# Eight rounds of attention and experts written out in a row, with waits for constant values

**Trace summary.** One profiled execution on the slowest core, in us unless ns is written; L12 is line 12 of the kernel. 1 busy time (PEld: TensorE's weight loads), 2 busy tenths in 40 slices (PEclk: granted clock), 3 DMA queues, 4 the chain that ended last, 5 costly groups with the idle time before them and its releaser, 6 DMA issues. The chain is left out here.

```text
span 2244.4 us, 56314 instructions
## 1 busy us (share of the span) xinstructions
PE 2068.5 (92%) x17544; PEld 1260.2 (56%) x17544; DVE 1694.1 (75%) x3186; ACT 1541.1 (69%) x3258; POOL 682.8 (30%) x638
## 2 busy tenths in 40 slices
PE   6938999999999999899999999999999999999537
PEld 4524566566656665565656665566566655666125
DVE  5447987878878887688878887788788887786453
ACT  3403778677787788577878778678877887877501
POOL 3066423133303231142303320323123321323663
PEclk9966999999999999899999999899999999999869
DMA  5794210022112211121102211221112211000544
GB/s 184 260 136 35 52 40 16 13 48 46 31 31 47 46 36 30 24 46 36 49 19 43 45 36 30 44 45 37 31 27 42 41 50 31 20 17 14 156 128 154
DMA packets 104327, 124.47 MB, mean 55 GB/s; under 512 B 44818, under 2 KB 80148, under 8 KB 102500
## 3 DMA queue, kind: packets, MB, share of 16 engines
q1 hardware_dynamic: 94948, 101.56, 20.4%
q0 software_dynamic: 9088, 19.22, 3.4%
HBM read 80.30 MB, written 39.92 MB: 54 GB/s over the span
## 5 line engine op out<-in xcount | busy, mean ns | idle before, releaser
L1259 DVE TENSOR_REDUCE part<-bank 128x1 f32<-128x512 f32 (+3 forms) x2304 | 1359.0, 641 | 343.3 <-PE bank L964 256.8
L816 ACT ACTIVATE zone<-bank 128x512 f32<-128x512 f32 (+3 forms) x2304 | 1154.8, 571 | 447.8 <-PE bank L986 259.4
L964 PE MATMUL bank<-k_op,q_op 48*128 48x512 f32 (+3 forms) x2304 | 844.8, 494 | 24.9 <-DMA k_op<-qk_d 15.6
L986 PE MATMUL bank<-q_op,k_op 50*128 50x512 f32 (+3 forms) x2304 | 821.3, 477 | 33.8 <-DMA q_op<-rows 18.5
L1016 PE MATMUL bank<-zone,v_op 128*17 128x512 f32 (+3 forms) x4608 | 570.9, 569 | 4.0 <-ACT zone L816 3.9
L986 PEld LDWEIGHTS bank<-q_op,k_op 50*128 50x128 f32 x2304 | 356.5, 188 | 274.1 <-issue 143.0
L964 PEld LDWEIGHTS bank<-k_op,q_op 48*128 48x128 f32 x2304 | 361.9, 191 | 216.8 <-issue 90.7
L719 POOL TENSOR_TENSOR tanh<-tanh,zone 128x512 f32<-128x512 f32 x160 | 205.1, 1282 | 889.5 <-ACT tanh L837 889.2
L1048 PE MATMUL bank<-slab_xt,w_sb 64*128 64x256 f32 x2560 | 403.6, 384 | 0.3 <-ACT slab_xt L846 0.3
L1062 PE MATMUL bank<-w_sb,zone 64*128 64x256 f32 x2560 | 393.9, 380 | 0.9 <-POOL zone L721 0.9
L1062 PEld LDWEIGHTS bank<-w_sb,zone 64*128 64x128 f32 x2560 | 287.4, 187 | 29.9 <-issue 6.4
(11 more groups left out here) (121 smaller groups left out, 1294.7 us busy)
## 6 DMA issues: line engine op xcount, KB each, us to landing
qk_d<-zone SPq DMA_DIRECT2D x16, 1024.0 KB, 5.4
q_op<-qk_d SPq DMA_DIRECT2D x48, 256.0 KB, 6.1
k_op<-qk_d SPq DMA_DIRECT2D x48, 256.0 KB, 6.2
y_d<-y_sb SPq DMA_DIRECT2D x40, 256.0 KB, 2.1
zone<-in_x SPq DMA_DIRECT2D x16, 512.0 KB, 6.9
w_sb<-in_w SPq DMA_DIRECT2D x32, 256.0 KB
w_sb<-in_w SPq DMA_DIRECT2D x8, 1024.0 KB
xn_d<-zone SPq DMA_DIRECT2D x8, 512.0 KB, 8.6
```

The costliest lines, as they stand in the source:

```text
L816: s.activation(prob[:, k % P_SLOTS, off:], bank[plan.bank[x]][:, 0:CH - off], ACT.Exp).then_inc(s_done, 1)
L964: last = t.matmul(o[:, 0:w], q_[own, i * P:(i + 1) * P], km[own, j * CH:j * CH + w], start=True, stop=True)
L986: last = t.matmul(o[:, 0:CH - off], k_[own, b * P:(b + 1) * P], q[own, c * CH + off:(c + 1) * CH], start=True, stop=True)
L1259: v.tensor_reduce(part[:, h, i, j:j + 1], bank[plan.bank[x]][:, 0:w], AX.X, ALU.max).then_inc(m_free, 1)
```

**Timings so far.**

| | value |
|---|---|
| time, median of 3 runs | 2249.14 us (2245.2 to 2253.01) |
| profiled execution, its own time | 2246.16 us |
| profiled execution, span | 2244.4 us |
| instructions in the span | 56314 |
| TensorE matmuls busy | 2068.5 us (92%), 17544 matmuls |
| TensorE weight loads busy | 1260.2 us (56%) |
| VectorE busy | 1694.1 us (75%) |
| ScalarE busy | 1541.1 us (69%) |
| GpSimd busy | 682.8 us (30%) |
| instruction queues (q8 and q14) | 3.69 MB in 291 packets, 0.8% of 16 DMA engines |

**Task.**

```python
xn = layernorm(x)                          # x: 1 x 4096 x 256
q, k, v = split_heads(xn @ wqkv.T)         # 16 heads of 16
a = softmax(q @ k.T / 4 + causal_mask) @ v
attn = merge_heads(a) @ wo.T
scores = softmax(xn @ wg)                  # 8 experts, top 2, capacity 1280 each
h = silu(slots[e] @ w1[e].T + b1[e])       # per expert e, hidden size 1024
y = h @ w2[e] + b2[e]
out = x + attn + layernorm(xn + sum(gate * y[pos])) * gamma + beta
```

**Change tried.** The hardware loop is gone: each engine's program contains all eight rounds one after the other, and every wait names a constant, so that the registers and their additions go. The start values and the leads that the registers needed go too. TensorE no longer waits at a round's end, and round_done no longer exists: the sync engine waits for the counts of finished M, S and expert steps instead, GpSimd's copy of v for the V steps of the round before last.

```diff
 class Waits:
-    def __init__(self, engine, sem, per_round, start=0, wait=None, per_pass=None, lead=0):
-        self.wait = wait or engine.wait_ge
-        self.engine, self.sem, self.at = engine, sem, start
...
-        engine.reg_mov(self.reg, start)
-        self.waited = False
+    def __init__(self, engine, sem, wait=None):
+        self.wait, self.sem, self.at = wait or engine.wait_ge, sem, 0
 
     def reach(self, value):
-        if value > self.at or not self.waited:
-            self.move(max(value, self.at))
-            self.waited = True
-            self.wait(self.sem, self.reg)
-
-    def move(self, value):
-        if value != self.at:
-            assert value > self.at, (self.sem.name, value, self.at)
-            self.engine.reg_add(self.reg, self.reg, value - self.at)
+        if value > self.at:
             self.at = value
...
+            self.wait(self.sem, value)
...
-def rounds(engine, one, waits):
-    one(0, 0, 0, FIRST)
-    for w in waits:
-        w.begin_loop()
-    with engine.Fori(0, ROUNDS // 2 - 1) as n:
-        one(2 * n + 1, n, 1, PLAN)
-        one(2 * n + 2, n + 1, 2, PLAN)
-        for w in waits:
-            w.end_pass()
-    one(ROUNDS - 1, ROUNDS // 2 - 1, 1, LAST)
+def rounds(one):
+    for r in range(ROUNDS):
+        one(r, FIRST if r == 0 else LAST if r == ROUNDS - 1 else PLAN)
...
             def sp_round(r, plan):
...
-                sp.wait_ge(round_done, r + 1)
-                if nth > 0:
-                    sp.sem_inc(idle, 1)
+                if r > 0:
+                    sp.wait_ge(m_ready, r * N_M)
+                    sp.wait_ge(s_ready, r * N_S)
+                    sp.wait_ge(f_ready, r * N_F)
                     sp.wait_ge(f_dve, r * SLABS)
-                sp.sem_inc(idle, 1)
...
             def v_operand(r, par):
-                wait(round_done, r)
+                if r > 1:
+                    wait(pv_done, P_SLOTS // GROUP + (r - 1) * N_V)
...
             def pe_round(r, plan):
...
-                pe.wait_ge(o_used, 2 + r * NC + NC)
-                pe.wait_ge(f_ready, r * N_F + N_F)
-                pe.sem_inc(round_done, 1)
```

More of the change, by code:

```diff
@@ L182 @@
 N_M, N_S, N_V, N_ROW = len(M_AT), len(S_AT), len(V_AT), 2 * NC
-LEAD_M = TPC * LEAD * (LEAD + 1)
 def finished(x):
@@ L223, in free_at @@
     return "D", nth * SLABS + x[1] + 1
-Y_STORES = (SLABS + 1) // 2, SLABS // 2
 CONSTS2 = 5 + 2 + 3 + 1 + E + 6
@@ L398, in build @@
         qk_load, w_load = [sem(f"qk_load{i}") for i in range(2)], [sem(f"w_load{i}") for i in range(2)]
-        v_ready, b1h_ready, round_done = sem("v_ready"), sem("b1h_ready"), sem("round_done")
+        v_ready, b1h_ready = sem("v_ready"), sem("b1h_ready")
         m_ready, m_free, s_ready, s_done = sem("m_ready"), sem("m_free"), sem("s_ready"), sem("s_done")
@@ L510, in load_ao, with sp_round @@
                     sp.dma_start(dst[i % 2], src[:, i * BT:(i + 1) * BT, :]).then_inc(b_load[i % 2], 16)
-            def sp_round(r, half, nth, plan):
-                par = nth % 2
+            def sp_round(r, plan):
+                half, par = divmod(r, 2)
                 last = plan is LAST
                 due = [] if last else loads(r + 1, 1 - par)
-                sp.wait_ge(round_done, r + 1)
-                if nth > 0:
-                    sp.sem_inc(idle, 1)
+                if r > 0:
+                    sp.wait_ge(m_ready, r * N_M)
+                    sp.wait_ge(s_ready, r * N_S)
+                    sp.wait_ge(f_ready, r * N_F)
                     sp.wait_ge(f_dve, r * SLABS)
-                sp.sem_inc(idle, 1)
                 if last:
@@ L532, in sp_round @@
                         c = x[1]
-                        rows_out.reach(row_count(x, nth, plan))
+                        rows_out.reach(row_count(x, r, plan))
                         for s in range(2):
@@ L547, in sp_round @@
                         f = x[1]
-                        buf = (nth * SLABS + f) % 2
-                        slabs_out.reach(nth * SLABS + f + 1)
+                        buf = (r * SLABS + f) % 2
+                        slabs_out.reach(r * SLABS + f + 1)
                         sp.sem_inc(idle, 1)
@@ L566, in _ @@
             sp.wait_ge(pos_ready, 1)
-            rows_out = Waits(sp, row_free, N_ROW, lead=LEAD)
-            slabs_out = Waits(sp, f_dve, SLABS)
-            rounds(sp, sp_round, (rows_out, slabs_out))
+            rows_out = Waits(sp, row_free)
+            slabs_out = Waits(sp, f_dve)
+            rounds(sp_round)
             def store_back(i, par):
@@ L696, in gather, with pool_round @@
                                          ).then_inc(slab_dma, 16)
-            def pool_round(r, half, nth, plan):
-                par = nth % 2
-                if nth > 0:
+            def pool_round(r, plan):
+                half, par = divmod(r, 2)
+                if r > 0:
                     half_bias(half, par)
@@ L706, in pool_round @@
                         f = x[1]
-                        turned_slabs.reach(nth * N_F + ITEM_AT[x] + 1)
+                        turned_slabs.reach(r * N_F + ITEM_AT[x] + 1)
                         if f + 1 < SLABS:
@@ L710, in pool_round @@
                         else:
-                            slabs_in.reach(32 * (nth * SLABS + SLABS))
+                            slabs_in.reach(32 * (r * SLABS + SLABS))
                             gather(r + 1, 0, True)
@@ L716, in pool_round @@
                         c8 = 4 * h + 2 * w
-                        halves.reach(nth * N_H + m + 1)
-                        z = hid[(nth * SLABS + f) % 2][:, c8:c8 + 2, :].rearrange("p c t -> p (c t)")
+                        halves.reach(r * N_H + m + 1)
+                        z = hid[(r * SLABS + f) % 2][:, c8:c8 + 2, :].rearrange("p c t -> p (c t)")
                         g.tensor_tensor(tanh[:, m % 2], tanh[:, m % 2], z, ALU.mult).then_inc(gated, 1)
-                        gates.reach(nth * N_H + m + 1)
+                        gates.reach(r * N_H + m + 1)
                         g.tensor_tensor(z, tanh[:, m % 2], z, ALU.add).then_inc(hid_done, 1)
             gather(0, 0, True)
[L724 to L728, removed]
+            turned_slabs = Waits(pool, f_ready, wait=wait)
+            slabs_in = Waits(pool, slab_dma, wait=wait)
+            halves = Waits(pool, g_act, wait=wait)
+            gates = Waits(pool, gated, wait=wait)
+            rounds(pool_round)
             wait(slab_dma, 32 * (ROUNDS * SLABS + 1))
@@ L804, in _, with act_round @@
                 act.wait_ge(split_store[i], 32 * (NC // 2 + 1))
-            def act_round(r, half, nth, plan):
-                par = nth % 2
+            def act_round(r, plan):
+                half, par = divmod(r, 2)
                 for x in plan.steps:
@@ L812, in act_round @@
                         off = max(0, b - TPC * c) * P
-                        scores.reach(nth * N_S + k + 1)
+                        scores.reach(r * N_S + k + 1)
                         if k % GROUP == 0:
-                            slots.reach(nth * N_V + k // GROUP + 1)
+                            slots.reach(r * N_V + k // GROUP + 1)
                         s.activation(prob[:, k % P_SLOTS, off:], bank[plan.bank[x]][:, 0:CH - off],
@@ L819, in act_round @@
                         c = x[1]
-                        sums.reach(P_SLOTS // GROUP + nth * N_V + V_AT[x] + 1)
-                        o_bufs.reach(nth * NC + c + 1)
+                        sums.reach(P_SLOTS // GROUP + r * N_V + V_AT[x] + 1)
+                        o_bufs.reach(r * NC + c + 1)
                         s.activation(o_sb[:, c % 2], v_bank[:, :], ACT.Copy).then_inc(o_ready, 1)
@@ L825, in act_round @@
                         m = hidden_at(f, w, h)
-                        hidden.reach(nth * N_F + ITEM_AT["H", f, w] + 1)
+                        hidden.reach(r * N_F + ITEM_AT["H", f, w] + 1)
                         if f == 0 and w == 0 and h == 0:
                             act.wait_ge(b1h_ready, r + 1)
-                        tanhs.reach(nth * N_H + m + 1)
+                        tanhs.reach(r * N_H + m + 1)
                         z = bank[plan.bank["H", f, w, h]]
@@ L832, in act_round @@
                             c8 = 4 * h + 2 * w + v
-                            s.activation(hid[(nth * SLABS + f) % 2][:, c8, :], z[:, v * D:(v + 1) * D], ACT.Identity,
+                            s.activation(hid[(r * SLABS + f) % 2][:, c8, :], z[:, v * D:(v + 1) * D], ACT.Identity,
                                          bias=b1h_sb[par][:, c8:c8 + 1], scale=0.5)
@@ L840, in act_round @@
                     elif x[0] == "X":
-                        hidden.reach(nth * N_F + ITEM_AT[x] + 1)
+                        hidden.reach(r * N_F + ITEM_AT[x] + 1)
                         z = bank[plan.bank[x]]
@@ L850, in _ @@
             act.sem_inc(o_ready, 1)
[L851 to L857, removed]
+            scores = Waits(act, s_ready)
+            slots = Waits(act, pv_done)
```

(128 more changed lines are left out.)

10 lines of the change are left out of this document (removed).

**Effect.** Change in run time: -1.7%.

The kernel after takes 2213.32 us (median of 4 runs, 2207.24 to 2216.49) against 2247.45 us before (4 runs). The ratio is 0.9828, with a 95% interval of 0.9801 to 0.9855: faster by 34 us. The profiled execution took 2215.14 us, its span is 2213.4 us.

A forecast was written before the change was run, and what follows sets the result against it. TensorE was taken to bound all eight rounds; about 20 us from the loop's returns, 1 to 3 from waits at a round's end and 3 from register additions, together about 25 of 2249, gave 2223 us, between 2198 and 2238.

The forecast's parts named there:

- The loop's returns: TensorE's two jumps back to the loop's head: gaps of 10.9 us together, with low clock behind them about 20 us saved.
- The waits at a round's end: TensorE's waits for its own work at the end of each round: removing them saves 1 to 3 us over eight rounds.
- The register additions: The addition before each wait, mostly hidden because TensorE's queue runs ahead: removing them saves 3 us, with an open end.
- The reset of waits at a loop's head: Resetting the waits at the loop's head: counted within the 3 us for register additions, no size of its own.
- late fetching of the longer code: Straight code fetched too late: four more gaps than removed, 10 us each, about 2290 us; chance of slower 0.04.

**Why the prediction came out in total but not in its parts.**

The main cause of the measured 34 us is that TensorE no longer stops for long at the borders between rounds, and that its clock hardly falls behind those stops any more: 32.5 us of the 34.4 us that the trace of the new kernel is ahead at the end of the rounds were gained at the seven borders. From shortly before round 1 into round 7 TensorE is idle for 17.6 us less and its same matmuls are busy for 15.8 us less. In the trace of the kernel before, the granted clock was at half rate (1.2 instead of 2.4 GHz) for 47.8 us between the end of round 0 and the end of round 7, after the change for 3.4 us.

The parts of the forecast, one by one:

- **The loop's returns stop TensorE for about 11 us and cost about 20 us with the low clock.** The two borders with a return (between rounds 2 and 3 and between 4 and 5) gained 12.6 and 9.7 us, 22.3 in all, so the place and the size there were right. The step that failed is the one from there to the jump: "written out, the code has no jump, so about 20 us go". With the loop alone written out, those two borders still lost 4.2 and 5.8 us against the final kernel, so the trace gives the jump 12.3 us there; over all seven borders the difference is 8 us, since that execution lost more than the kernel before at the first and the last of them. The medians give 18.4 us (2252.09 to 2233.65; interval of the ratio 0.9833 to 0.9949). The stop itself is shown to be TensorE's own branch: it took 5.2 and 4.0 us when it returned and 0.083 us when it fell through, and writing out TensorE alone brought 2233.94 us, the same as writing out every engine. With every engine but TensorE written out, the stops were still there, at 4.5 us the longest, and the time was 2242.82 us. The Trainium skill, "Runtime: NRT & Kernel Launch", section "Instruction fetch mechanics", says that prefetch is purely sequential and a taken branch to a page that isn't held must first fetch it. The trace agrees with that, in that only returning branches stalled, and only those over about 9,800 TensorE instructions: the returns of a loop of about 175 took 0.21 and 0.24 us. The fetch itself was not isolated here.
- **The waits at a round's end: 1 to 3 us.** Put back alone, as constants, they cost nothing that can be seen (2211.95 us). With the raise behind them that told other engines of the round's end it was 2217.27 us, with an interval that meets that of the new kernel, and 0.3 us at each of six borders in the trace, 1.8 us in all. So the size was right, but it belongs to the raise: it shares one instruction with the waits, which runs only when TensorE's last transposes have ended, and the next matmul stands behind it.
- **The register additions: 3 us.** All six looped rounds, away from their borders, differ by 0.8 us between the traces, so there they were hidden even more than forecast. An addition before every wait of the new kernel gave 2219.59 us, with an interval that meets that of the new kernel, so a cost of some us is not excluded.
- **The reset of waits at a loop's head "is within that".** This is the term that was mis-sized. The reset makes the first wait on each semaphore ask for everything of the round before; without waits and raise at a round's end, TensorE then stops for 0.6 to 1.4 us at every second border, where at three of the four the trace names VectorE's last normalization as what it waits for. Kept as constants, with nothing else of the old loop, these waits gave 2221.95 us against 2213.32 us, with intervals that just meet (from 0.9850, and up to 0.9855). Together with the register additions they gave 2226.62 us, clear of the new kernel (from 0.9864). I had not read the condition in the class of waits as a wait that delays anything.
- **Low clock at borders without a return.** The forecast had it only behind the returns. The trace of the kernel before also has it behind gaps of 0.69 and 0.81 us at the border of rounds 0 and 1, and of 0.45 and 0.64 us at that of 3 and 4; the change gained 3.5 and 3.7 us at these two.

The forecast of 2223 us was 10 us too high, within its range. What it left out, the stops at the reset borders with their low clock, is larger than that: between writing the loop out and the final kernel lie 24 us at the seven borders of the trace, and 20 us by the medians. It came near partly by luck, because it gave the whole of the two return borders to the jump. So roughly half of the gain is the loop's return (18 us by the medians; the interval with TensorE alone written out allows 11 to 27 us), and the rest is the looser waits, the missing raise and the missing additions together. With the loop written out and the registers kept, taking away the waits and the raise at a round's end, with the sync engine and GpSimd released by other counts, made no difference clear of the intervals (ratio 0.9880 against 0.9891). How that rest divides stays open, since the chance of low clock behind a gap moves single executions by as much as the parts differ. The strongest way to the other side, late fetching of the longer code, did not appear: the new kernel's list of waits has no gap of TensorE without a releaser between 300 and 1900 us.

**What to carry to other kernels.**

On a saturated TensorE, look at the borders of the loop first: stops of half a microsecond can cost several through the clock that falls behind them (with the registers kept, gaps of 0.44 and 0.65 us at one border went with 5.6 us lost). A return over a long body is one such stop (4.0 to 5.2 us here, against 0.2 us over a short one); a wait that is stricter than its step needs, because a counter was reset, is another. Whether that wait can be loosened inside the loop, without unrolling, was not tried. Register additions in the middle of a full queue cost under 1 us in six rounds of the trace, but an instruction of its own that waits for the engine's last results holds up what stands behind it, here by 0.3 us.

**What the runs showed of the hardware that was not expected.**

- The returning compare-and-branch of the long loop took 5.2 and 4.0 us on TensorE's queue, that of a short one 0.21 and 0.24 us, and the one that fell through 0.083 us. The Trainium skill, "Advanced Engine Details and Errata", section "Control Flow Timing", gives about 108 ns for one. The measurement decides: only the branch that isn't taken is near that. The other engines stop at their returns too, but behind the branch's record: 2.4 to 4.1 us until the next instruction on ScalarE, VectorE and the sync engine.
- The same short gaps don't always bring low clock: behind 0.57 us at the border of rounds 4 and 5 the clock stayed at 1.00 when the strict waits were constants, behind 0.65 us at the same border it fell when they were registers. In the new kernel with an addition before each wait, run times from 2209.09 to 2226.34 us went with mean granted clocks from 0.965 down to 0.957.
- The longer program did not raise the instruction traffic. The change lowered it in the span from 3.69 to 2.79 MB; with the loop written out and the registers kept it was 3.50 MB, and with register additions alone put back into the new kernel it was 3.50 MB again, so most of the fall goes with the missing register instructions.
